# Combining the last two groups of half-side means in place in a convolution and Haar kernel

### What does this kernel compute?

```python
def _L0_conv_ref(x, ...):
    ...
    k = jnp.einsum('ijk,imk->ijmk', hx, hy)[0]      # filter is a product of a row and a column part
    ...
    y = jnp.fft.irfft2(u_f * k_f, s=(fft_size, fft_size))[..., :L, :L]
    return y + x * bias[:, None, None]

def _L1_conv_ref(x, v, conv_w, tau):
    f1 = haar2d(x)
    for i in range(v.shape[0]):
        f3 = f1 * v[i]
        f4 = jnp.einsum('bchw,oc->bohw', f3, conv_w[i])
        acc = acc + jnp.sign(f4) * jax.nn.relu(jnp.abs(f4) - tau[i])
    return haar2d(acc, inverse=True) + x
```

### What does the change do?

With NEAR = 2, the second transfer of each half leaves out the last two items' groups (four of its 30 rows): its load and its combining are scheduled two steps earlier, and it waits for two items fewer. The means of these last two groups are combined on partition 0 by three VectorE instructions on 512 elements each (sum into `near_sum`, difference in place, copy of the sum): `couple_upper` at step end + 7 for the upper half, `couple_near` at step end + 39 for the lower one. `near_sum` lies in the first partition of `edge`, so both wait until the transfers are back, and the next batch's first load waits for `near_ready`. In the lower half `turn` waits for `near_ready` in place of the last thresholded item.

```diff
--- before.py
+++ after.py
@@ -11,6 +11,7 @@
 EMB, ORDER = 33, 64
 UNITS = CH // 2
 ITEMS = P // 4
+NEAR = 2
 EDGE = P + 2
 NET = 2 * SIDE + 4 * ORDER + 4
 PAD = 2 * SIDE
@@ -116,7 +117,7 @@
     load_at, turn_at = {}, {}
     for b in range(BATCH):
         end = last_forward_step(b)
-        for n, last_item in enumerate((end - 11, end + 4, end + 22, end + 37)):
+        for n, last_item in enumerate((end - 11, end + 4 - NEAR, end + 22, end + 37 - NEAR)):
             load_at[last_item + 2] = (b, n)
             turn_at[last_item + 3] = (b, n)
     return load_at, turn_at
@@ -227,6 +228,9 @@
         edge_ready = sem("edge_ready")
         edge_back = sem("edge_back")
         side_step = sem("side_step")
+        upper_step = sem("upper_step")
+        near_step = sem("near_step")
+        near_ready = sem("near_ready")
         split_ready = sem("split_ready")
         turned_ready = sem("turned_ready")
         cols_psum = sem("cols_psum")
@@ -295,13 +299,15 @@
 
                 h, part = divmod(n, 2)
                 a = 2 + part * 2 * (ITEMS // 2)
-                e = 2 * ITEMS if part else a + 2 * (ITEMS // 2)
+                e = 2 * (ITEMS - NEAR) if part else a + 2 * (ITEMS // 2)
                 return coef[0:1, h, block, a:e, :, :].rearrange("p g c r -> p g (c r)"), e - a
 
             def load_edge(b, n):
                 h, part = divmod(n, 2)
-                sp.wait_ge(thresholded, b * 2 * ITEMS + (h * (ITEMS + 1) + (ITEMS // 2, ITEMS - 1)[part]))
+                sp.wait_ge(thresholded, b * 2 * ITEMS + (h * (ITEMS + 1) + (ITEMS // 2, ITEMS - 1 - NEAR)[part]))
                 after(sp, edge_back, 32 * (4 * b + n))
+                if n == 0:
+                    after(sp, near_ready, b)
                 if n == 1:
                     sp.wait_ge(coarse_ready, b + 1)
                 if n == 2:
@@ -521,7 +527,7 @@
                 if h == 0:
                     act.wait_ge(split_ready, b + 1)
                 else:
-                    act.wait_ge(thresholded, (b + 1) * 2 * ITEMS)
+                    act.wait_ge(near_ready, b + 1)
                 act.wait_ge(edge_back, 32 * (4 * b + 2 * h + 2))
                 after(act, cols_psum, v - 1)
                 nc.scalar.copy(turned[:, v % 2, :, :, :].rearrange("p c b (g r) -> p c (b g) r", r=2),
@@ -634,13 +640,32 @@
                 V.tensor_copy(coarse[0], pair_sum[:, :, :]).then_inc(ready, 1)
 
             def combine_edge(b, n):
-                rows_n = 2 * (ITEMS // 2 - n % 2)
+                rows_n = 2 * (ITEMS // 2 - n % 2 * (1 + NEAR))
                 dve.wait_ge(edge_loaded, 32 * (4 * b + n + 1))
                 V.tensor_tensor(edge[0:rows_n, 2, :], edge[0:rows_n, 0, :], edge[0:rows_n, 1, :], ALU.add)
                 V.tensor_tensor(edge[0:rows_n, 3, :], edge[0:rows_n, 0, :], edge[0:rows_n, 1, :], ALU.subtract
                                 ).then_inc(edge_ready, 1)
 
+            near = [coef[0:1, 1, m, 2 * (ITEMS - NEAR):2 * ITEMS, :, :].rearrange("p g c r -> p (g c r)") for m in range(NBLK)]
+            near_sum = edge[0:1, :, :].rearrange("p a n -> p (a n)")[:, 0:NEAR * 2 * 2 * CH]
+
+            def couple_near(b):
+
+                dve.wait_ge(thresholded, (b + 1) * 2 * ITEMS)
+                V.tensor_tensor(near_sum, near[0], near[1], ALU.add).then_inc(near_step, 1)
+                V.tensor_tensor(near[1], near[0], near[1], ALU.subtract).then_inc(near_step, 1)
+                dve.wait_ge(near_step, 2 * b + 2)
+                V.tensor_copy(near[0], near_sum).then_inc(near_ready, 1)
+
             side = [coef[0:1, :, m, 0:2, :, :].rearrange("p h g c r -> p h (g c r)") for m in range(NBLK)]
+            upper = [coef[0:1, 0, m, 2 * (ITEMS - NEAR):2 * ITEMS, :, :].rearrange("p g c r -> p (g c r)") for m in range(NBLK)]
+
+            def couple_upper(b):
+
+                V.tensor_tensor(near_sum, upper[0], upper[1], ALU.add).then_inc(upper_step, 1)
+                V.tensor_tensor(upper[1], upper[0], upper[1], ALU.subtract).then_inc(upper_step, 1)
+                dve.wait_ge(upper_step, 3 * b + 2)
+                V.tensor_copy(upper[0], near_sum).then_inc(upper_step, 1)
 
             def couple_sides(b):
 
@@ -662,8 +687,15 @@
                 if step + 1 in item_at:
                     scale(item_at[step + 1])
                 for b in range(BATCH):
+                    if step == last_forward_step(b) + 7:
+                        dve.wait_ge(edge_back, 32 * (4 * b + 2))
+                        dve.wait_ge(thresholded, b * 2 * ITEMS + ITEMS - 1)
+                        couple_upper(b)
+                    if step == last_forward_step(b) + 39:
+                        dve.wait_ge(edge_back, 32 * (4 * b + 4))
+                        couple_near(b)
                     if step == last_forward_step(b) + 8:
-                        dve.wait_ge(edge_back, 32 * (4 * b + 2))
+                        dve.wait_ge(upper_step, 3 * b + 3)
                         couple(b, lambda: dve.wait_ge(thresholded, b * 2 * ITEMS + ITEMS + 1), split_step, side_step)
                         couple_sides(b)
                 if step in edge_turn_at:
```

### What did one profiled run look like?

One profiled execution on the slowest core, in us unless ns is written; L12 is line 12 of the kernel. 1 busy time (PEld: TensorE's weight loads), 2 busy tenths in 40 slices (PEclk: granted clock), 3 DMA queues, 4 the chain that ended last, 5 costly groups with the idle time before them and its releaser, 6 DMA issues.

```text
span 1961.8 us, 45506 instructions
## 1 busy us (share of the span) xinstructions
PE 1828.5 (93%) x16912; PEld 1694.6 (86%) x16912; DVE 1494.9 (76%) x1886; ACT 1475.3 (75%) x2564; POOL 1259.7 (64%) x772
## 2 busy tenths in 40 slices
PE   5989998899989999899998999989998999988879
PEld 4889997799979999889987999879997999977767
DVE  3435668799966767899994677879996667789978
ACT  2666777788857777788885777878885777778866
POOL 1335888766745676876782666786664576687850
PEclk9999999999999999999999999999999999989989
DMA  6998775577777888567777888757777788824347
GB/s 191 278 267 235 223 223 152 155 219 221 233 245 235 246 257 247 158 199 230 216 227 241 247 249 258 217 153 229 216 227 256 226 256 246 252 98 157 120 139 244
DMA packets 291512, 426.18 MB, mean 217 GB/s; under 512 B 25888, under 2 KB 159584, under 8 KB 291296
## 3 DMA queue, kind: packets, MB, share of 16 engines
q1 hardware_dynamic: 291296, 423.27, 71.1%
HBM read 287.67 MB, written 134.48 MB: 215 GB/s over the span
## 4 chain that ended last, share of the span: by engine, by line
PE 70%; DVE 12%; issue 7%; DMA 7%; ACT 2%; SPq 1%; POOL 1%; DVEq 0%; ACTq 0%; POOLq 0%
PE ps L442 11%; PE ps L402 9%; PE ps L451 9%; PE ps L393 9%; PE ps L429 7%; PE ps L415 7%; PE ps L392 5%; PE ps L404 5%; PE ps L430 5%; PE ps L459 5%; DMA toep_y<-taps_dram 3%; DVE mixed L600 3%; DVE mixed L607 2%; DVE cols L616 2%; DVE conv L592 1%
## 5 line engine op out<-in xcount | busy, mean ns | idle before, releaser
L685 POOL TENSOR_TENSOR rest<-conv,parts 128x512 f32<-128x512 f32 x256 | 404.9, 1582 | 475.9 <-ACT parts L493 441.7
L692 POOL TENSOR_TENSOR mixed<-mixed,t_sb 128x1024 f32<-128x1024 f32 x256 | 524.4, 2048 | 156.3 <-ACT mixed L517 154.5
L607 DVE SCALAR_TENSOR_TENSOR mixed<-mixed,signs 128x1024 f32<-128x1024 f32 x256 | 424.2, 1657 | 4.0 <-POOL mixed L692 3.8
L592 DVE SCALAR_TENSOR_TENSOR conv<-img,bias_sb,ps 128x256 f32<-128x256 f32 x512 | 222.4, 475 | 194.4 <-PE ps L404 175.0
L393 PE MATMUL ps<-toep_x,img 128*128 128x128 f32 x2048 | 337.5, 277 | 9.2 <-DMA toep_x<-taps_dram 6.0
L699 POOL TENSOR_TENSOR coef<-mixed 128x512 f32<-128x512 f32 x256 | 341.9, 1335 | 3.5 <-DVE mixed L607 3.5
L442 PE MATMUL ps<-mix,spec 64*128 64x128 f32 x4096 | 303.6, 288 | 37.1 <-DVE mixed L600 31.2
L402 PE MATMUL ps<-toep_y,rows 128*128 128x256 f32 x1024 | 311.4, 386 | 19.9 <-DVE conv L592 13.8
L600 DVE TENSOR_TENSOR mixed<-ps,v_sb 128x1024 f32<-128x1024 f32 x256 | 310.3, 1212 | 7.8 <-PE ps L442 7.8
L442 PEld LDWEIGHTS ps<-mix,spec 64*128 64x128 f32 x4096 | 255.4, 191 | 69.1 <-issue 36.2
L451 PE MATMUL ps<-inv_half,turned 128*128 128x128 f32 x2048 | 279.1, 281 | 33.6 <-DVE cols L616 22.1
(11 more groups left out here) (48 smaller groups left out, 2845.3 us busy)
## 6 DMA issues: line engine op xcount, KB each, us to landing
toep_y<-taps_dram SPq DMA_DIRECT2D x256, 256.0 KB, 4.6
conv_dram<-conv SPq DMA_DIRECT2D x256, 256.0 KB, 5.2
img<-in_x SPq DMA_DIRECT2D x128, 512.0 KB, 5.5
done<-conv_dram SPq DMA_DIRECT2D x214, 256.0 KB, 5.0
out<-done SPq DMA_DIRECT2D x214, 256.0 KB, 4.8
img<-in_x SPq DMA_DIRECT2D x128, 256.0 KB, 4.2
toep_x<-taps_dram SPq DMA_DIRECT2D x128, 256.0 KB, 4.1
toep_x<-taps_dram SPq DMA_DIRECT2D x128, 128.0 KB, 3.7
```

Source lines behind the costliest of these rows:

```text
L607: V.scalar_tensor_tensor(mixed[:, k % 3, :], mixed[:, k % 3, :], 0.0, signs[:, k % 2, :], ALU.max, ALU.mult).then_inc(soft_ready, 1)
L685: G.tensor_tensor(rest[:, :], conv[:, u % 2, :, :].rearrange("p c w -> p (c w)"), parts[:, u % 2, 0, :], ALU.subtract).then_inc(rest_ready, 1)
L692: G.tensor_tensor(v, v, t_sb[:, h * ITEMS + q, :].unsqueeze(2).to_broadcast([P, 16, CH]), ALU.subtract).then_inc(diff_ready, 1)
```

### How fast was the old version?

| what | before |
|---|---|
| median of 3 executions | 1953.01 us (1951.02 to 1967.5) |
| the profiled execution, its own time | 1963.61 us |
| its span in the trace | 1961.8 us |
| mean granted TensorE clock | 0.979 |
| PE busy | 1828.5 us (93%) |
| DVE busy | 1494.9 us (76%) |
| ACT busy | 1475.3 us (75%) |
| POOL busy | 1259.7 us (64%) |
| DMA, hardware queue | 423.27 MB, 71.1% of 16 engines |
| the chain that ended last | PE 70%, DVE 12%, issue 7%, DMA 7% |

### What was predicted before the run?

TensorE was taken to bound most of the span but to stand idle where the change acts; 30.5 - 1.8 - 4 - 4 + 3 = 24 us gained, so 1929 us, range 1917 to 1945 us.

### Did it help?

Faster: a run takes 0.58% less time than it did.

The changed kernel takes 1947.11 us (median of 14 executions, 1941.97 to 1954.08), the kernel before 1958.53 us (14 executions beside them). The ratio is 0.9942, with a 95% interval of 0.9927 to 0.9957: faster by 0.58%, about 11 us, where 24 us were forecast.

The account below looks back on a forecast made before the run.

Parts of the forecast that it names:

- The idle time to be won: TensorE's waits around each lower half's last transfer: 21.6 us in the first three batches, 8.9 us in the last, 30.5 at most.
- The step that failed: Lower half's last transfer, moved two steps ahead: its way back has two steps to land in and should vanish from the path.
- The 1.8 us: Three added VectorE instructions for each half, about 0.68 + 0.68 + 0.41 us; in the last batch's lower half fully on the path.
- the 4 us for the load's wait: VectorE now waits for the transfer's load while items run: 1 us taken for each batch, 4 us lost.
- the 4 us for the added instructions: Added VectorE instructions outside the last batch's lower half: perhaps a third on the path, 4 us, as TensorE has queued work.
- the 3 us for the upper half: The upper half's earlier return gives back some 3 us, as an estimate.
- The chance of 0.34: Whole kernel: the chance given to a time within 1% of the kernel before.

### Why was the prediction right in its direction and wrong in its size?

**The main cause.** The change gave the last transfer's way back two steps before ScalarE needs it, but put it on VectorE's path one step earlier. The in-place combining keeps its sum in partition 0 of the tile `edge`, from which a combined row is still being sent back, so in that place it must wait for the transfer: 20.4 us in four waits. VectorE works in order, so the residual additions and column copies behind it stand still too, and TensorE's waits for them, ahead of the inverse row matmuls, grow from 5.3 to 22.1 us. With the scratch on a partition that no transfer uses and the wait left out, the kernel took 0.9833 of the kernel before (30.9 us less by the medians); with the scratch moved but the wait kept, 0.9948 (9.9 us less); the changed kernel, run beside that one, took 0.9936. The wait thus cost about 21 us by these two differences; with the change in the lower halves alone, in kernels run beside each other, it cost 14.8 us (1944.58 against 1929.74 us). Either is more than the 11 us that the change as made brought in.

**The idle time to be won** was forecast at 30.5 us, 21.6 us in three batches and 8.9 us in the last. The waits named for it did go: those ahead of the inverse column matmuls fell from 33.6 to 0.6 us. The idle time did not go with them. From a lower half's last threshold product to the next batch's first scaling, or to the end, TensorE was idle for 41.6 us before and 30.3 us after the change, 11.3 us less; without the wait for the return it was idle for 17.5 us, 24.1 us less.

**The step that failed** is the sentence that the way back "then has two steps to land in and should vanish from the path". The diff shows the wait for the return right ahead of the lower half's in-place combining, one step after the transfer's combining and not two, and the sum has no term for it. The 1.8 us were counted for the three instructions alone, as if they could start at once. In the last batch of the changed kernel VectorE waited 3.37 us for the return before them, and TensorE then 3.37 us for VectorE. This wait, at 15 to 21 us, is larger than the whole miss of 13 us (24 forecast, 11 measured).

**The rest of the sum came out too low.** Without the wait the kernel won 30.9 us and not 24, so the other terms were off by some 7 us the other way, and the miss of 13 us is smaller than the one step that failed would have made it: luck, and not working. One part is the clock, which has no term in the sum (below). How the rest divides among the 4 us for the load's wait, the 4 us for the added instructions and the 3 us for the upper half was not separated.

**The last batch.** Two steps did not cover the way back even with the wait left out: there ScalarE still waited 5.60 us for the return, though this cost TensorE no more than 0.6 us. The stretch to the end fell from 69.8 to 64.3 us, 5.5 us where 7.1 us net (8.9 less 1.8) had been counted. TensorE's idle time in it fell by 6.7 us (15.2 to 8.4 us), and its busy time rose by 1.2 us.

**The load's wait** was forecast to cost 4 us as it moved among the items. In fact VectorE's waits for loads fell from 62.0 to 40.5 us. The kernel without the wait for the return still has 38.7 us of them and takes 0.9833 of the kernel before, so this was not what ate the gain.

**The upper half** was forecast to give back 3 us. With the change in the upper halves alone the kernel took 0.9998 (0.9984 to 1.0012) of the kernel before: nothing measurable. Both sides of it show in the traces. VectorE's wait for the upper half's return, 9.6 us before, is gone, but the cost of the added instructions was under-sized: they were priced at 1.8 us a batch by like instructions that ran while GpSimd was idle, and among the items they took 4.4 to 5.1 us, 18.6 us in four batches. In the lower halves they took 1.8 us, as priced. The chance of 0.34 given to a change within 1% is where the result fell.

**The clock** took a share of what the wait cost. The mean granted TensorE clock is 0.979 before, 0.982 in the changed kernel and 0.987 without the wait. The 16912 matmuls are the same, and TensorE's busy time is 1828.5, 1826.4 and 1818.0 us: of the 16.8 us between the spans of the last two, 8.4 us are shorter busy time. The two levels show in single rows: before the change the eight inverse column matmuls after the 8.88 us gap took 2.07 us, and eight like them at 1911.28 us took 1.05 us. A stretch's mean lies between the levels. The one after the third batch's lower half is the clearest, in the kernel before and in the changed one (columns: window, length, busy time of PE, PEld, DVE, ACT and POOL, PEclk, DMA share, GB/s):

```profile
1491.30:1524.70 33.40, 24.67 (x195) 22.41 (x193) 13.58 (x25) 13.57 (x26) 8.57 (x7) 0.85 0.76 245
```

```profile
1481.60:1511.40 29.80, 22.70 (x195) 20.16 (x193) 14.65 (x27) 13.54 (x26) 7.75 (x7) 1.00 0.74 233
```

The same 195 matmuls are busy for 24.67 us at a mean clock of 0.85 and 22.70 us at 1.00. The Trainium skill, TensorE: Matmul & The Clock Gate, section The HAM clock gate, says that a gate sets the rate, full (2.4 GHz) or half (1.2 GHz), by how busy the engine has been recently; by that rule, the trace agrees. The other stretches don't repeat this gain: over all four TensorE is busy for 126.4 us before (seven matmuls fewer) and 127.3 us after the change, and over the whole span its busy time fell by 2.1 us (1828.5 to 1826.4). So the clock had at most a small part in the 11 us that the change brought.

### What carries over to other kernels?

When work is taken off a transfer's path, look at where its scratch lies: a buffer shared with rows still in flight turns the wait that was to be removed into one on another engine, and whatever stands behind it in that engine's queue pays as well. List each wait that a change writes, with the event that ends it, and give it a term in the sum; here one line of the diff cost 15 to 21 us, and the kernel without it won 31 us. Price a small instruction from a stretch like the one it will run in, not from an idle one.

### What did the runs show of the hardware that was not expected?

Three instructions on a single partition (512 elements each) take 0.68 + 0.67 + 0.41 us where GpSimd is idle, and far longer among the items: 4.4 to 5.1 us for the three in each of the four upper halves. Timeline of the changed kernel, VectorE and GpSimd, the last batch's upper half:

```profile
1745.45 1.24 DVE L665 TENSOR_TENSOR edge<-coef 1x512 f32<-1x512 f32 x1
1746.11 1.72 POOL L731 TENSOR_TENSOR coef<-mixed 128x512 f32<-128x512 f32 x1
1746.62 1.75 DVE L666 TENSOR_TENSOR coef<-coef 1x512 f32<-1x512 f32 x1
...
1748.36 1.90 POOL L724 TENSOR_TENSOR mixed<-mixed,t_sb 128x1024 f32<-128x1024 f32 x1 [0.53 <-ACT mixed L523]
1748.41 2.13 DVE L668 COPY coef<-edge 1x512 f32<-1x512 f32 x1
```

They take 1.24 + 1.75 + 2.13 = 5.1 us. The copy starts 0.05 us after GpSimd's subtraction and ends at 1750.54 us, 0.28 us after it (1748.36 + 1.90 = 1750.26 us), as if it had stood still until GpSimd was done. The Trainium skill, SBUF — State Buffer, section SBUF: two separate sides, describes a pair of ports shared by these two engines, taken by one of them for a whole instruction while the other is blocked; by that rule, the trace agrees, and it holds for an instruction on one partition too. No run here takes GpSimd's work away to show it by itself.
